# MoE weight tiles quantised in place in a ring of eight buffers, the four w2 blocks scaled and clipped by VectorE

## What was changed

Tiles are scaled, rounded and put back in the buffer that they were loaded into; there are eight such buffers, and a load waits until TensorE has transposed the tile that was there. ScalarE scales 8 of a unit's 12 blocks, with one rounding by VectorE for the eight; VectorE scales the other four itself, one instruction a block, with one clip for the four. The scale steps are seven where they were eight, and stand apart among other work of a tick. Extremes are found six ticks ahead. The copies of w1 and w3, and the additions of two slots, are one instruction each. TensorE's token rows come at tick 0, and the slots' weight addresses are loaded inside the hidden products of the first two slices.

```diff
+OWN = 4
+TILES = 8
+STATS, SCALE_LAG, ROUND_LAG = 6, 3, 2
@@ quantisation_scales (also used for the w_attn blocks in an earlier phase)
-    step(dve.tensor_tensor(s[:, BASE, :], s[:, LO, :], s[:, INV, :], ALU.mult))
-    step(dve.tensor_scalar(s[:, BASE, :], s[:, BASE, :], -1.0, ROUND, ALU.mult, ALU.add))
-    step(dve.tensor_scalar(s[:, BASE, :], s[:, BASE, :], ROUND, 0.0, ALU.subtract, ALU.max))
-    step(dve.tensor_scalar(s[:, BASE, :], s[:, BASE, :], 15.0, None, ALU.min))
+    step(dve.scalar_tensor_tensor(s[:, BASE, :], s[:, LO, :], -1.0, s[:, INV, :], ALU.mult, ALU.mult))
+    step(dve.tensor_scalar(s[:, BASE, :], s[:, BASE, :], ROUND, ROUND, ALU.add, ALU.subtract))
+    step(dve.tensor_scalar(s[:, BASE, :], s[:, BASE, :], 0.0, 15.0, ALU.max, ALU.min))
@@ buffers
-        raw = [m.sb(f"raw{i}", [P, BLK, GS]) for i in range(5)]
-        deq = [m.sb(f"deq{i}", [P, BLK, GS]) for i in range(3)]
+        tile = [m.sb(f"tile{i}", [P, BLK, GS]) for i in range(TILES)]
-        psT = [m.ps(f"psT{i}", [P, T]) for i in range(2)]
+        psT, psV = m.ps("psT", [P, 2, T]), m.ps("psV", [P, T])
-        psY = [m.ps(f"psY{i}", [P, D]) for i in range(3)]
+        psY = m.ps("psY", [P, 2, D])
@@ loads
-            for u in range(5, N):
-                sp.wait_ge(scaled, 3 * (u - 5) + 3)
+            for u in range(TILES, N):
+                sp.wait_ge(turned, 2 * (u - TILES) + 2)
                 load_unit(sp, u)
@@ VectorE
+            def own_scale(u):
+                if u % 2 == 0:
+                    dve.wait_ge(scales_ready, u // 2 + 1)
+                s = scales_in(u)
+                for b in range(BLK - OWN, BLK):
+                    ins = dve.tensor_scalar(tile[u % TILES][:, b, :], tile[u % TILES][:, b, :], s[:, INV, b:b + 1], s[:, SHIFT, b:b + 1],
+                                            ALU.mult, ALU.subtract)
+                ins.then_inc(own_scaled, 1)
+            def own_clip(u):
+                dve.wait_ge(own_scaled, u + 1)
+                w = tile[u % TILES][:, BLK - OWN:, :]
+                dve.tensor_scalar(w, w, ROUND_UP, ROUND_UP + 15.0, ALU.max, ALU.min).then_inc(rounded, 1)
-            def round_unit(u, r):
-                dve.wait_ge(scaled, 3 * u + r + 1)
-                round_groups(dve, deq[u % 3][:, 4 * r:4 * r + 4, :]).then_inc(rounded, 1)
+            def round_unit(u):
+                dve.wait_ge(scaled, u + 1)
+                round_groups(dve, tile[u % TILES][:, 0:BLK - OWN, :]).then_inc(rounded, 1)
@@ VectorE's tick
-                    for s in slots_of(pair):
-                        add_slot(pair // PAIRS, s)
-                if live(tick + 1):
-                    round_unit(tick + 1, 2)
-                if live(tick + 4):
-                    ins = extremes(tick + 4)
-                if live(tick + 2):
-                    round_unit(tick + 2, 0)
-                if live(tick + 4) and tick % 2:
-                    step(ins)
-                    quantisation_scales(step, scales[(tick + 4) // 2 % 3]).then_inc(scales_ready, 1)
-                if live(tick + 2):
-                    round_unit(tick + 2, 1)
+                    add_pair(pair)
+                if scaling:                               # every second tick; parts 1 to 6 stand between the others
+                    scales_part(ahead // 2, 0)
+                if live(tick + STATS):
+                    extreme(tick + STATS, HI, ALU.max)
+                if live(tick + ROUND_LAG):
+                    round_unit(tick + ROUND_LAG)
+                if live(tick + SCALE_LAG):
+                    own_scale(tick + SCALE_LAG)
+                if live(tick + STATS):
+                    extreme(tick + STATS, LO, ALU.min)
+                if live(tick + SCALE_LAG):
+                    own_clip(tick + SCALE_LAG)
@@ ScalarE's tick
-                    w13_unit(tick, 0)
-                    w13_unit(tick, 1)
-                    scale_blocks(tick + 2, 0)
-                    scale_blocks(tick + 2, 1)
-                    scale_blocks(tick + 2, 2)
+                    scale_blocks(tick + SCALE_LAG, range(0, 4))
+                    w13_unit(tick)
+                    scale_blocks(tick + SCALE_LAG, range(4, 6))
+                    scale_blocks(tick + SCALE_LAG, range(6, BLK - OWN))
@@ TensorE
-            at = [[pe.value_load(g["slot_weights"][0:1, k, s:s + 1], min_val=0, max_val=W2_FROM - W13) for s in range(SLOTS)]
-                  for k in range(2)]
+            at = [[], []]
...
                 for n, s in enumerate(some):
+                    if f < 2:
+                        at[f].append(pe.value_load(g["slot_weights"][0:1, f, s:s + 1], min_val=0, max_val=W2_FROM - W13))
```

More of the change, by code:

```diff
@@ L800 @@
 HI, LO, SCALE, INV, BASE, SHIFT = range(6)
-SCALE_STEPS = 8
+SCALE_STEPS = 7
 def quantisation_extremes(dve, w, s):
@@ L1398 @@
 HIDDEN_AT, OUTPUT_AT = 5, 7
+OWN = 4
+TILES = 8
+SCALE_PARTS = 7
+STATS, SCALE_LAG, ROUND_LAG = 6, 3, 2
 def pair_at(first, tick):
@@ L1414, in phase_experts @@
     N = E * FT
-    TICKS = range(-4, N + OUTPUT_AT + 1)
+    TICKS = range(-STATS, N + OUTPUT_AT + 1)
     with ExitStack() as ctx:
         m = Memory(nc, ctx, "moe_")
-        raw = [m.sb(f"raw{i}", [P, BLK, GS]) for i in range(5)]
-        deq = [m.sb(f"deq{i}", [P, BLK, GS]) for i in range(3)]
-        scales = [m.sb(f"scales{i}", [P, 6, 2 * BLK]) for i in range(3)]
+        tile = [m.sb(f"tile{i}", [P, BLK, GS]) for i in range(TILES)]
+        scales = [m.sb(f"scales{i}", [P, 6, 2 * BLK]) for i in range(4)]
         weights = m.sb("weights", [P, W2_FROM + 2 * E * D])
@@ L1426, in phase_experts @@
         gain = m.sb("gain", [P, KC])
-        psT = [m.ps(f"psT{i}", [P, T]) for i in range(2)]
+        psT, psV = m.ps("psT", [P, 2, T]), m.ps("psV", [P, T])
         psH = [m.ps(f"psH{i}", [P, 2, 2, P]) for i in range(2)]
         psU = m.ps("psU", [P, 2, P])
-        psY = [m.ps(f"psY{i}", [P, D]) for i in range(3)]
-        loaded = [m.sem(f"loaded{i}") for i in range(5)]
+        psY = m.ps("psY", [P, 2, D])
+        loaded = [m.sem(f"loaded{i}") for i in range(TILES)]
         rows_loaded, gathered = [m.sem(f"rows_loaded{i}") for i in range(TT)], [m.sem(f"gathered{i}") for i in range(TT)]
-        names = ("gain_loaded rows_turned rows_copied scales_ready scaled rounded dequantised turned w13_ready "
-                 "w2_ready hidden_ready silu_done gate_done up_turned up_ready y_ready y_added dve_step begun y_stored "
+        names = ("gain_loaded rows_turned rows_copied scales_ready scaled own_scaled rounded dequantised turned w13_ready "
+                 "w2_ready hidden_ready silu_done gate_done up_turned up_ready y_ready y_added dve_step scale_step extremes_done begun y_stored "
                  "added stored").split()
-        (gain_loaded, rows_turned, rows_copied, scales_ready, scaled, rounded, dequantised, turned, w13_ready,
-         w2_ready, hidden_ready, silu_done, gate_done, up_turned, up_ready, y_ready, y_added, dve_step, begun, y_stored,
+        (gain_loaded, rows_turned, rows_copied, scales_ready, scaled, own_scaled, rounded, dequantised, turned, w13_ready,
+         w2_ready, hidden_ready, silu_done, gate_done, up_turned, up_ready, y_ready, y_added, dve_step, scale_step, extremes_done, begun, y_stored,
          added, stored) = (m.sem(n) for n in names)
@@ L1440, in phase_experts @@
         row_groups = [range(s, min(s + TT, SLOTS)) for s in range(0, SLOTS, TT)]
+        row_bank = lambda i: (psY[:, 0, :], psY[:, 1, :])[i % 2]
         block = ctx.enter_context(nc.Block())
@@ L1446, in scales_in, with w13_at, load_unit @@
         def scales_in(u):
[L1447 to L1451, removed]
+            return scales[u // 2 % 4][:, :, u % 2 * BLK:(u % 2 + 1) * BLK]
+        def w13_at(f, e):
+            return (e + (E - TWICE[0] if e in TWICE and f % 2 else 0)) * W13
         def w2_at(f, e):
             return W2_FROM + (f % 2 * E + e) * D
-        def load_unit(sp, u):
-            sp.dma_start(raw[u % 5][:, :, :], dram["w_moe"][u, :, :].rearrange("p (b k) -> p b k", b=BLK)).then_inc(loaded[u % 5], 16)
         def last_slot(e):
             return min(TT * e + TT - 1, SLOTS - 1)
+        def load_unit(sp, u):
+            sp.dma_start(tile[u % TILES][:, :, :], dram["w_moe"][u, :, :].rearrange("p (b k) -> p b k", b=BLK)).then_inc(loaded[u % TILES], 16)
         @block.sync
@@ L1464, in _ @@
             sp.dma_start(gain[:, :], dram["g2_cols"]).then_inc(gain_loaded, 16)
-            for u in range(5):
+            for u in range(TILES):
                 load_unit(sp, u)
@@ L1469, in _ @@
                 sp.dma_start(y[:, s, :], g["sorted_in"][s * P:(s + 1) * P, :]).then_inc(rows_loaded[s // TT], 16)
[L1470 to L1471 removed]
+            for u in range(TILES, N):
+                sp.wait_ge(turned, 2 * (u - TILES) + 2)
                 load_unit(sp, u)
             for s in range(SLOTS):
[L1474 removed]
+                sp.wait_ge(y_added, PAIRS * (FT - 1) + s // 2 + 1)
```

(164 more changed lines are left out.)

## The program it belongs to

```python
def qgroup(w):                       # NBITS, GS = 4, 128; QMAX = 15
    w2 = w.reshape(-1, GS)
    wmax = jnp.max(w2, -1, keepdims=True)
    wmin = jnp.min(w2, -1, keepdims=True)
    scales = jnp.clip(wmax - wmin, 1e-05, None) / QMAX
    base = jnp.clip(jnp.round(-wmin / scales), 0.0, QMAX)
    wq = (jnp.clip(jnp.round(w2 / scales) + base, 0.0, QMAX) - base) * scales
    return wq.reshape(shp)
...
for e in range(E):                   # E = 8 experts, top 2 of them for each of 1024 tokens in the reference's layout
    up = jax.nn.silu(hn @ qgroup(w1[e]).T) * (hn @ qgroup(w3[e]).T)
    moe = moe + rw[:, e:e + 1] * (up @ qgroup(w2[e]).T)
```

## Baseline

| what | before |
|---|---|
| median of three runs | 1600.68 us |
| the profiled execution | 1603.46 us |
| its span | 1601.7 us |
| mean granted clock of TensorE | 0.927 |
| busy: TensorE | 1353.0 us (84%) |
| busy: VectorE | 1197.7 us (75%) |
| busy: ScalarE | 1094.8 us (68%) |
| busy: GpSimd | 848.7 us (53%) |

### Its profile

How to read it: one execution, slowest core, us unless ns; L and a number is a source line. 1 busy time by engine, 2 the same in 40 slices (tenths; PEclk the granted TensorE clock), 3 DMA queues, 4 the chain that set the end, 5 groups by cost and what they waited for, 6 DMA issues and landing times.

```text
span 1601.7 us, 27404 instructions
## 1 busy us (share of the span) xinstructions
PE 1353.0 (84%) x7558; PEld 954.8 (60%) x7558; DVE 1197.7 (75%) x2627; ACT 1094.8 (68%) x2818; POOL 848.7 (53%) x1715
## 2 busy tenths in 40 slices
PE   5998687799588876893369999999999999999994
PEld 2565354577245533853257777777777777777772
DVE  3676356788536448522889999999999999999943
ACT  1575365577136422710399999999999999999950
POOL 1344234366023200312387888887788778888742
PEclk9999799899799878995669999999999999999997
DMA  8002431442100000001633333333333333333204
GB/s 308 21 8 80 153 111 44 144 127 88 40 14 15 1 7 0 1 2 52 236 119 119 119 119 119 119 119 113 115 111 117 119 119 119 119 119 119 80 29 149
DMA packets 61451, 148.81 MB, mean 93 GB/s; under 512 B 7296, under 2 KB 30336, under 8 KB 61184
## 3 DMA queue, kind: packets, MB, share of 16 engines
q1 hardware_dynamic: 60032, 142.93, 26.3%
q0 software_dynamic: 1280, 4.20, 0.8%
HBM read 136.10 MB, written 11.01 MB: 92 GB/s over the span
## 4 chain that ended last, share of the span: by engine, by line
DVE 26%; PE 8%; issue 8%; ACT 7%; POOL 3%; DMA 1%; DVEq 0%; POOLq 0%; SPq 0%; ACTq 0%
DVE moe_scales L806 8%; DVE moe_scales L807 6%; ACT moe_deq L826 5%; PE moe_psH L1655 5%; DVE moe_deq L832 4%; DVE moe_y L1510 3%; POOL moe_deq L838 2%; DVE moe_up L1500 1%; PE moe_psT L1644 1%; PE moe_psY L1675 1%; ACT moe_weights L1564 1%; DVE moe_scales L815 1%; PE moe_psU L1663 1%; DVE moe_scales L817 1%; ACT moe_weights L1571 0%
## 5 line engine op out<-in xcount | busy, mean ns | idle before, releaser
L838 POOL TENSOR_SCALAR moe_deq<-moe_deq,moe_scales 128x128 f32<-128x128 f32 x1344 | 613.4, 475 | 170.9 <-DVE moe_deq L832 170.9
L826 ACT ACTIVATE moe_deq<-moe_raw,moe_scales 128x128 f32<-128x128 f32 x1344 | 553.3, 496 | 37.7 <-DVE moe_scales L820 37.7
L1655 PE MATMUL moe_psH<-moe_weights,moe_tokens 128*128 x1680 | 386.8, 383 | 0.0
L1655 PEld LDWEIGHTS moe_psH<-moe_weights,moe_tokens 128*128 128x128 f32 x1680 | 311.7, 191 | 39.8
L1644 PEld LDWEIGHTS moe_psT<-ident,moe_deq 128*128 128x128 f32 x1344 | 164.1, 144 | 90.7 <-issue 63.7
L1644 PE MATMUL moe_psT<-ident,moe_deq 128*128 128x128 f32 x1344 | 192.1, 279 | 18.3 <-ACT moe_weights L1571 13.1
L806 DVE TENSOR_REDUCE moe_scales<-moe_raw 128x12 f32<-128x1536 f32 x112 | 194.7, 1739 | 15.2 <-DMA moe_raw<-w_moe_dram 15.2
L1675 PE MATMUL moe_psY<-moe_weights,moe_upT 128*128 x420 | 198.5, 593 | 0.0
L807 DVE TENSOR_REDUCE moe_scales<-moe_raw 128x12 f32<-128x1536 f32 x112 | 194.6, 1737 | 0.0
L832 DVE TENSOR_SCALAR moe_deq<-moe_deq 128x512 f32<-128x512 f32 x336 | 144.8, 444 | 16.8 <-ACT moe_deq L826 16.6
L1564 ACT ACTIVATE moe_weights<-moe_psT 128x512 f32<-128x512 f32 x224 | 121.0, 596 | 14.5 <-PE moe_psT L1644 13.9
(11 more groups left out here) (389 smaller groups left out, 2246.6 us busy)
## 6 DMA issues: line engine op xcount, KB each, us to landing
moe_raw<-w_moe_dram SPq DMA_DIRECT2D x112, 768.0 KB, 4.3
wT<-enc_dram SPq DMA_DIRECT2D x16, 512.0 KB, 6.8
mlp_raw<-w_mlp_dram SPq DMA_DIRECT2D x32, 256.0 KB, 3.6
blocks<-w_attn_dram SPq DMA_DIRECT2D x16, 320.0 KB, 2.9
sorted_in<-causal SPq DMA_DIRECT2D x1, 3840.0 KB, 22.3
moe_y<-sorted_in SPq DMA_DIRECT2D x15, 256.0 KB, 9.8
sorted_out<-moe_y SPq DMA_DIRECT2D x15, 256.0 KB, 2.0
start_key_raw<-key_mask_dram SPq DMA_DIRECT2D x1, 2048.0 KB, 13.4
```

The source lines that it names most:

```text
L826: ins = act.activation(out[:, b, :], w[:, b, :], ACT.Relu, bias=s[:, BASE, b:b + 1], scale=s[:, INV, b:b + 1])
L838: ins = pool.tensor_scalar(w[:, b, :], w[:, b, :], s[:, SHIFT, b:b + 1], s[:, SCALE, b:b + 1], ALU.add, ALU.mult)
L1655: ins = pe.matmul(psH[pair % 2][:, n, :, :].rearrange("p a n -> p (a n)"), tokens[:, c, s * P:(s + 1) * P], weights[:, ds(here + c * 2 * P ...
```

## Measured

The kernel now needs 3.7% more time.

The changed kernel took 1659.94 us, median of four runs (1655.91 to 1661.88), against 1600.82 us for the kernel before in the same comparison: a ratio of 1.0367, 95% interval 1.0345 to 1.039. It is slower by 59 us.

A forecast was written before the change was run, and what follows sets the result against it. VectorE was to bound the tick, TensorE right below: 1.9 us goes, 1.8 to 2.1 comes, likeliest 6.75 us, saving 7 us over about 101 full ticks. With smaller terms outside them: 1594 us, 8 in 10 between 1568 and 1618.

The forecast's parts named there:

- three engines were full: Experts' phase before the change: VectorE busy 98.0 of 100 us, ScalarE 98.5, TensorE 96.7; afterwards VectorE alone the limit.
- four own scalings of 128 elements: VectorE's added work each tick: 0.13 us each if streaming like the rounding, 0.19 at half rate, so 0.5 to 0.8.
- a tick of 6.75 us: Likeliest full tick in the experts' phase, within 6.65 to 7.0 us, against 6.82 before.
- The clip: VectorE's added clip of its own blocks in each tick, put at 0.33 us.
- The seven scale steps without their stalls: VectorE's scale steps, set apart in the tick: about 0.35 us a tick, replacing eight at 0.9 a tick.
- the roundings and scale steps that were removed: Work taken from VectorE each tick: three roundings, 1.0 us, and eight scale steps, 0.9 us; together 1.9.
- More extremes ahead of tick 0: Start of the experts' phase: two more units of extremes before tick 0 cost about 8 us.
- Two lighter ticks at the end: End of the experts' phase: two lighter ticks return nearly as much as the 8 us for early extremes.
- The address loads in the first two slices: Slot addresses loaded inside the first 15 ticks with products add perhaps 5 us.
- The ticks without products: Ticks of the experts' phase without products, bound by ScalarE before, give some 3 us.
- strongest way to a slower kernel: Own scalings stream at half rate, address loads cost their full 0.67 us each, ticks last 6.95 us; ending near 1625 us.
- the earlier phase's shorter scale steps: Phase before the experts' phase: its shorter scale steps give 1 or 2 us.

## Looking back

### Why the prediction was wrong

**The outcome and its cause.** The change made the kernel slower by 3.7% (1659.94 us against 1600.82), where 1594 us was forecast, because VectorE, already busy for 98 of 100 us, was given more work than was taken from it. A tick is one unit of twelve weight blocks and one pair of token slots. Scaling four of the twelve blocks itself cost VectorE 1.02 us a tick and the clip of them 0.41, and its work rose from 6.79 to 7.22 us a tick. With this part taken out, ScalarE scaling all twelve blocks and the rest of the change left in, the kernel took 1588.68 us, 0.9913 of the kernel before; with two blocks instead of four it took 1594.56 us, 0.9947. So the rest of the change gains 14.8 us and the four blocks cost some 71.

**What bounds the kernel.** The prediction said that three engines were full, that ScalarE would no longer be the limit and that VectorE would be. That held: afterwards VectorE was busy for 99.8 us of 100 and ScalarE for 72.

**The step that failed: the price of what VectorE gets.** The prediction put four own scalings of 128 elements at 0.13 us each if they stream like the rounding, 0.19 at half that rate, and took a tick of 6.75 us as likeliest. They cost 0.256 each, above both bounds. With two constants in the place of the two per-partition scalars the same instructions cost 0.13 us, the streaming price, and the kernel took 1605.35 us. So the operands read from memory were the missing term: 0.126 us an instruction, 0.5 a tick, 55 us over the kernel. The prediction took its price from an instruction that has constants only.

The right price stood in the trace of the kernel before, in its earlier phases. The first instruction below scales 512 elements with two per-partition scalars, the two merged in the third row with one each:

```profile
5.91 0.55 DVE L163 TENSOR_SCALAR a<-x,start_norm_mv,start_norm_small 128x512 f32<-128x512 f32 x1
6.37 0.69 DVE L134 BATCH_NORM_STATS2 start_norm_raw<-x 128x6 f32<-128x512 f32 x1
...
562.66 0.88 DVE L162 TENSOR_SCALAR attn_out_normed_x<-a,attn_out_norm_small 128x512 f32<-128x512 f32 x2
563.46 0.68 DVE L773 TENSOR_TENSOR x<-x,attn_out_acc 128x512 f32<-128x512 f32 x1
```

From start to start that is 0.46 us with two scalars in memory and 0.40 with one, where a rounding of 512 elements, with constants, costs 0.33. Each scalar adds 0.06 to 0.07 us, and two add 0.13 to 512 elements as they add 0.126 to 128. The missing term is thus a fixed one for each instruction and not a slower rate, which was the only dearer case that the prediction priced.

The Trainium skill, "Vector Engine (DVE) Microarchitecture Reference", section 5.2, gives VectorE's one-source instructions a slope of 1.0417 ns a column at its lower rate and about 75 ns an instruction; an estimate from it, 128 columns at twice that rate and the fixed part, is 0.142 us. The run with constants is near it, at 0.130; with the scalars read from memory the trace has 0.256, and the measurement decides.

**Two smaller terms of the same step.** The clip was put at 0.33 us and cost 0.41; with GpSimd's work cut to two blocks of twelve it cost 0.333, so 0.08 a tick is contention with GpSimd. How much it is depends on when the two meet: in the kernel with constants the clip cost 0.35 while GpSimd was busy for 84 us of 100. The Trainium skill, "SBUF — State Buffer", section "Who interferes with whom", says that the two engines share a pair of ports and that a VectorE instruction in a two-port mode and one of GpSimd block each other; the trace agrees for the clip, 488 ns falling to 411 with GpSimd's work cut, and shows no loss for the own scalings between 900 and 1500 us, 335 ns against 340. The seven scale steps without their stalls were put at 0.35 us a tick and came to 0.49. The shortest of them cost 0.08 us, but the reciprocal 0.21, the one that multiplies LO by INV 0.23 and the first 0.18. The prediction's own terms add up to a tick of 6.7 us with scalings at 0.13 and 7.0 at 0.19, so its 6.75 stood near the cheaper price. Against that price the scalings cost 0.50 us more, the clip 0.08 and the scale steps 0.14. Two things went the other way: the roundings and scale steps that were removed had cost 2.02 us, where 1.9 was put, and adding two slots at once saved 0.08. That leaves about 0.5 us, and the tick was 7.27 instead of 6.75.

**The terms outside the full ticks.** More extremes ahead of tick 0 were put at 8 us; from VectorE's first reduction to the first copy of the token rows it took 27.9 us instead of 19.7, so 8.2. Two lighter ticks at the end were to return nearly as much and did not: they took 4.84 and 6.70 us, where the same two ticks took 13.64 together in the kernel before, so 2.1 us came back. The address loads in the first two slices were put at 5 us; over the first 15 ticks the changed kernel lost 8.5 us, where 15 ticks at the later rate lose 7.1, so about 1.4 us is left for them. (With two blocks on VectorE the first 15 ticks took 5.0 us more than at the later rate; whether the loads are the reason was not isolated.) The ticks without products were to give 3 us and gave 0.6. Two costs were not seen at all. The waits below point for both to the two PSUM banks that replaced three, though no run isolates that: the copies of the token rows took 13.3 us instead of 10.6 (VectorE waits for TensorE's transposes), and behind the last gate product the output products wait for the additions, 4.0 us in all. VectorE's timeline of the changed kernel, the row copies:

```profile
789.08 1.39 DVE L1558 TENSOR_SCALAR moe_tokens<-moe_psY,moe_gain 128x512 f32<-128x512 f32 x2
791.09 1.60 DVE L1558 TENSOR_SCALAR moe_tokens<-moe_psY,moe_gain 128x512 f32<-128x512 f32 x2 [0.61 <-PE moe_psY L1686]
793.12 1.60 DVE L1558 TENSOR_SCALAR moe_tokens<-moe_psY,moe_gain 128x512 f32<-128x512 f32 x2 [0.42 <-PE moe_psY L1686]
```

and TensorE's, its last output products:

```profile
1630.22 1.98 PE L1726 MATMUL moe_psY<-moe_weights,moe_upT 128*128 x4 [1.53 <-DVE moe_y L1553]
1633.81 1.12 PE L1726 MATMUL moe_psY<-moe_weights,moe_upT 128*128 x2 [1.61 <-DVE moe_y L1553]
```

**The way to the other side.** The prediction's strongest way to a slower kernel was own scalings that stream at half rate beside dear address loads, ending near 1625 us. It had the right place, the own scalings, but not the mechanism, and fell short, since its worst price, 0.19 us, was still below the measured one, and in this kernel the address loads hardly counted.

**What stays open.** Why reading a scalar from memory costs some 0.06 us was not tried. It was not isolated why the groups of four alternate between 0.93 and 1.08 us or more. In the ticks before the first products some groups took 1.68 us, as the one at 810.96 us; with GpSimd nearly idle they took 1.09, so there GpSimd does slow them, while between 900 and 1500 us it does not. The gain of the rest of the change was not taken apart either. That the earlier phase's shorter scale steps give 1 or 2 us can't be told: VectorE's first reduction of the experts' phase came at 764.3 us before and between 757.7 and 763.7 us in the five changed kernels, whose earlier phases are the same.

### What to carry to other kernels

When work moves to an engine that is itself full, add up that engine's own tick from start-to-start differences, and take the price of each new instruction from one of the same form, operands included: here two scalars in memory doubled a 128-element instruction. Such an instruction may stand in another phase of the same trace, as it did here. ScalarE's scalings cost about 0.4 us each, more than VectorE's 0.256, and were still in the better place, as VectorE had no time left. Set the split by the engines' sums: with no blocks moved ScalarE was full at 6.59 us, with two VectorE at 6.70, with four VectorE at 7.27.

### What the runs showed of the hardware

- A VectorE tensor-scalar of 128x128 float32 in SBUF cost 0.256 us from start to start with two per-partition scalars in memory and 0.130 with two constants; its mean duration was 335 and 211 ns. With 512 elements it cost 0.46 us with two such scalars, 0.40 with one and 0.33 with none: about 0.06 for each, at either length.
- The same operation with constants cost 0.33 us for 512 elements with GpSimd nearly idle, 0.60 for 1024, 0.74 for 1280 and 0.87 for 1536: about 0.27 for each 512 more.
- Steps of 24 elements that each wait for the one before cost 0.21 to 0.34 us; put apart among longer instructions the plainest fell to 0.08 to 0.10, while the reciprocal still cost 0.21 and the step with two tensor inputs and a constant 0.23. That last one cost 0.10 in the kernel where ScalarE scales all twelve blocks, so its neighbours bear on it.
- ScalarE copied 1024 elements from PSUM in one instruction for 0.90 us, where two of 512 cost 0.97.
